# All rows sent ahead of the gate matrix, Wm and W1; norm vectors in one transfer; the first stage as lists of steps

**Trace summary.** One profiled execution on the slowest core, in us unless ns is written; L12 is line 12 of the kernel. 1 busy time (PEld: TensorE's weight loads), 2 busy tenths in 40 slices (PEclk: granted clock), 3 DMA queues, 4 the chain that ended last, 5 costly groups with the idle time before them and its releaser, 6 DMA issues.

```text
span 304.8 us, 7187 instructions; the slowest of 8 cores (300.6 to 304.8 us)
## 1 busy us (share of the span) xinstructions
PE 280.7 (92%) x1906; PEld 262.4 (86%) x1906; DVE 229.4 (75%) x617; ACT 123.7 (41%) x282; POOL 167.3 (55%) x316
## 2 busy tenths in 40 slices
PE   8499888889897999999999999999999998999992
PEld 7498658789897999999999999999989876789771
DVE  1587578987977688797796797697978787877565
ACT  3355865655032224414404205214142477564441
POOL 3154858787787686756746846437202034551073
PEclk9979999999998899999999999999999999999998
DMA  6999941000000000000000000000000000011001
GB/s 153 305 273 125 310 151 77 3 0 2 2 3 0 1 2 0 4 0 2 1 2 1 4 0 0 3 0 2 2 2 0 1 3 0 2 35 37 1 11 60
DMA packets 5702, 12.06 MB, mean 40 GB/s; under 512 B 800, under 2 KB 2976, under 8 KB 5536
## 3 DMA queue, kind: packets, MB, share of 16 engines
q1 hardware_dynamic: 5664, 11.61, 14.1%
HBM read 10.56 MB, written 1.05 MB: 38 GB/s over the span
## 4 chain that ended last, share of the span: by engine, by line
PE 63%; DVE 9%; issue 8%; POOL 7%; DMA 5%; SPq 3%; ACT 2%; DVEq 1%; POOLq 0%; ACTq 0%
PE b_X L106 26%; PE b_F L106 14%; PE c_S L106 7%; DMA x<-x_in 5%; PE c_Y L106 3%; PE c_T L1855 3%; DVE x L1822 2%; POOL b_rstd L1001 2%; DVE b_acc L1364 1%; SPq L283 1%; PE b_X L1478 1%; PE a_kvp L584 1%; PE b_X L1480 1%; PE b_X L1479 1%; PE c_T L106 1%
## 5 line engine op out<-in xcount | busy, mean ns | idle before, releaser
L106 PE MATMUL b_X<-w_lo,b_h2T_hi 128*128 128x384 f32 x224 | 71.7, 320 | 2.8 <-DVE b_acc L1364 2.6
L106 PE MATMUL b_X<-w_hi,b_h2T_hi 128*128 128x384 f32 x224 | 69.7, 311 | 0.0
L106 PE MATMUL b_X<-w_hi,b_h2T_lo 128*128 128x384 f32 x224 | 69.4, 310 | 0.0
L1364 DVE SCALAR_TENSOR_TENSOR b_acc<-b_X,b_mask,b_acc 128x384 f32<-128x384 f32 x112 | 59.7, 546 | 9.3 <-ACT b_acc L1169 5.1
L106 PEld LDWEIGHTS b_X<-w_lo,b_h2T_hi 128*128 128x128 f32 x224 | 42.6, 190 | 4.6 <-issue 4.2
L106 PEld LDWEIGHTS b_X<-w_hi,b_h2T_hi 128*128 128x128 f32 x224 | 42.6, 190 | 0.2
L106 PEld LDWEIGHTS b_X<-w_hi,b_h2T_lo 128*128 128x128 f32 x224 | 42.6, 190 | 0.0
L1731 POOL TENSOR_TENSOR x<-x,c_term 128x256 f32<-128x256 f32 x24 | 17.7, 737 | 23.9 <-ACT c_term L1771 21.5
L1141 ACT ACTIVATE b_u<-x,b_negmur,b_rstd 128x256 f32<-128x256 f32 x14 | 7.7, 594 | 33.3 <-POOL b_negmur L1032 33.3
L999 POOL TENSOR_SCALAR b_ve<-b_mv 128x2 f32<-128x2 f32 x24 | 6.3, 262 | 26.6 <-DVE b_mv L1248 25.2
L1001 POOL TENSOR_TENSOR b_rstd<-b_ve,minus_half 128x2 f32<-128x2 f32 x24 | 18.2, 757 | 3.6
(11 more groups left out here) (296 smaller groups left out, 864.0 us busy)
## 6 DMA issues: line engine op xcount, KB each, us to landing
x<-x_in SPq DMA_DIRECT2D x3, 512.0 KB, 9.5
raw_early<-Wkvq SPq DMA_DIRECT2D x4, 384.0 KB, 20.6
w_raw<-Wkvq SPq DMA_DIRECT2D x4, 384.0 KB, 12.7
w_raw<-xT_in SPq DMA_DIRECT2D x2, 512.0 KB, 11.2
wo_raw<-Wo SPq DMA_DIRECT2D x1, 1024.0 KB, 4.9
out<-x SPq DMA_DIRECT2D x4, 256.0 KB, 2.5
a_xT<-xT_in SPq DMA_DIRECT2D x2, 256.0 KB, 4.4
x<-x_in SPq DMA_DIRECT2D x2, 256.0 KB, 6.7
```

The source lines that it names most:

```text
L106: last = eng.matmul(out, a, b, start=(begin and i == 0), stop=(end and i == n - 1))
L1364: dve.scalar_tensor_tensor(out=acc[:, b % 2, i, 0:w], in0=expert_bank(k)[:, 0:w], scalar=mask[:, b % 2, i, e:e + 1], in1=acc[:, b % 2, i, ...
```

**Old kernel.**

| | us |
|---|---|
| time, median of 3 runs (lowest, highest) | 305.62 (305.29, 305.68) |
| the profiled execution | 306.37 |
| its span on the slowest core (core 4) | 304.8 |
| spans of cores 0 to 7 | 301.2, 301.3, 302.2, 300.6, 304.8, 300.7, 304.1, 301.1 |
| TensorE (PE) busy, slowest core | 280.7 (92%) |
| VectorE (DVE) busy | 229.4 (75%) |
| GpSimd (POOL) busy | 167.3 (55%) |
| ScalarE (ACT) busy | 123.7 (41%) |

**Reference program.**

```python
feat = jax.nn.elu(q) + 1.0                      # q = x @ Wq, also K; V = q / L
KV = jnp.einsum('nshd,nshv->nhdv', K, V)
Ksum = K.sum(axis=1)
Z = 1.0 / (jnp.einsum('nlhd,nhd->nlh', Q, Ksum) + ATTN_EPS)
msg = jnp.einsum('nlhd,nhdv,nlh->nlhv', Q, KV, Z) * L
msg = msg.reshape(B, L, D) @ Wm
x = x + _layernorm(msg, g1, b1)
mlp = jax.nn.relu(msg @ W1) @ W2
x = x + _layernorm(mlp, g2, b2)
...
logits = xn @ sn - jax.nn.sigmoid(gates)        # sn: sim_matrix, columns of unit length
q = jnp.einsum('tc,ecd,te->td', x, q_proj, m)   # k, v alike; m: the mask from the logits
scores = jnp.einsum('bqd,bkd->bqk', qh, kh) / jnp.sqrt(jnp.asarray(D, qh.dtype))
...
final = jnp.einsum('td,edc,te->tc', attn_out, o_proj, m * routing_weights)
```

**Change tried.** The loads of stage one are issued in another order: all blocks of xT and x first, then the gate matrix (sim) and gates, Wm, W1, W2. The four norm vectors (g1, g2, b1, b2) are one input of 1024 numbers, broadcast to 128 partitions in one transfer instead of four. Stage one is cut into named steps, queries and sums by halves of a block, and each engine runs them by a list of its own (PE_FIRST, DVE_FIRST, ACT_FIRST, POOL_FIRST). The lists of stages two and three are new as well, with the same steps in another order; two of them are shown here. The arithmetic stays the same.

```diff
+PE_FIRST = """project_q:0:0 project_q:0:1 project_q:1:0 project_q:1:1 values_keys:0:0 values_keys:0:1 project_q:2:0
+    project_q:2:1 fold_weights:0 sim_norms project_q:3:0 values_keys:1:0 project_q:3:1 values_keys:1:1
+    values_keys:2:0 fold_weights:1 turn_features values_keys:2:1 values_keys:3:0 values_keys:3:1 fold_weights:2
+    turn_kv den fold_gw:0 fold_gw:1 turn_scaled key_sums fold_g"""
+DVE_FIRST = """centre_wq split_near:0:0 wq_low stats_of:0:0 stats_of:0:1 moments:0 split_near:0:1 split_near:1:0 split_near:1:1
+    stats_of:1:0 stats_of:1:1 negatives:0:0 negatives:0:1 moments:1 features:0:0 features:0:1 stats_of:2:0
+    split_near:2:1 stats_of:2:1 moments:2 sim_square split_near:3:1 negatives:1:0 negatives:1:1 stats_of:3:0
+    features:1:0 stats_of:3:1 negatives:2:0 features:1:1 sim_sum moments:3 negatives:2:1 features:2:0 negatives:3:0
+    features:2:1 negatives:3:1 features:3:0 features:3:1 w2_low key_column masked_kv key_heads kvT_copy sim_split
+    den scaled_features gw_low:0 gw_low:1 f_low g_low"""
+ACT_FIRST = """split_high:0:0 wq_high split_high:0:1 split_high:1:0 split_high:1:1 scaled_queries:0:0 scaled_queries:0:1
+    exps:0:0 exps:0:1 split_high:2:0 split_high:2:1 scaled_queries:1:0 split_high:3:0 split_high:3:1
+    scaled_queries:1:1 exps:1:0 exps:1:1 scaled_queries:2:0 fold_copy:0 exps:2:0 scaled_queries:2:1 base:0 exps:2:1
+    scaled_queries:3:0 scaled_queries:3:1 gate_exp exps:3:0 exps:3:1 fold_copy:1 w2_high features_turned base:1
+    high_weights:0 fold_copy:2 gw_high:0 gw_high:1 f_high key_sums g_high"""
+POOL_FIRST = """triangle row_scales:0 order_tables base_scales:0 row_scales:1 split_low:2 split_low:3 base_scales:1 row_scales:2
+    row_scales:3 bias_sum sim_norm base_scales:2 key_diagonal:0 base_scales:3 sigmoid key_diagonal:1"""
...
+        def run(text, steps):
+
+            for name, _, parts in plan(text):
+                steps[name](*parts)
...
                 for k in range(n):
                     part = slice(k * BLOCK // n, (k + 1) * BLOCK // n)
                     sp.dma_start(xT(b)[:, :, part], t["xT_in"][:, b, :, part]).then_inc(xT_in[b][k], 16)
-                if b == NB - 1:
-                    sp.dma_start(wm[:, :, :], t["Wm"]).then_inc(wm_in, 16)
-                    sp.dma_start(w1[:, :, :], t["W1"]).then_inc(w1_in, 16)
                 for k in range(n):
                     part = slice(b * TILES + k * TILES // n, b * TILES + (k + 1) * TILES // n)
                     sp.dma_start(x[:, part, :], t["x_in"][:, part, :]).then_inc(x_in[b][k], 16)
-                if b == 0:
-                    sp.dma_start(sim[:, :, :], t["sim"]).then_inc(sim_in, 16)
-                    sp.dma_start(gates[:, 0, :], t["gates"].partition_broadcast(P)).then_inc(sim_in, 16)
+            sp.dma_start(sim[:, :, :], t["sim"]).then_inc(sim_in, 16)
+            sp.dma_start(gates[:, 0, :], t["gates"].partition_broadcast(P)).then_inc(sim_in, 16)
+            sp.dma_start(wm[:, :, :], t["Wm"]).then_inc(wm_in, 16)
+            sp.dma_start(w1[:, :, :], t["W1"]).then_inc(w1_in, 16)
             sp.dma_start(w2_raw[:, :, :], t["W2"]).then_inc(w2_in, 16)
-            for dst, name in ((t["g1b"], "g1"), (t["g2b"], "g2"), (b1b, "b1"), (b2b, "b2")):
-                sp.dma_start(dst[:, :], t[name].partition_broadcast(P)).then_inc(vec_in, 16)
+            sp.dma_start(t["vectors"][:, :], t["norms"].partition_broadcast(P)).then_inc(vec_in, 16)
             sp.dma_start(t["bias"][:, P:PAIR], t["pair_bias"]).then_inc(t["bias_in"], 16)
 
             for n in range(E):
...
-            row_scales(0)
-            row_scales(1)
-            split_low(2)
-            base_scales(0)
-            base_scales(1)
-            row_scales(2)
-            split_low(3)
-            row_scales(3)
-            base_scales(2)
-            base_scales(3)
-            pool.wait_ge(gate_dve, 1)
...
+            def bias_sum():
+                pool.wait_ge(vec_in, 16)
+                pool.tensor_tensor(t["b12"][:, :], t["vectors"][:, 2 * C:3 * C], t["vectors"][:, 3 * C:4 * C], ALU.add).then_inc(tables, 1)
+
+            run(POOL_FIRST, dict(triangle=triangle, order_tables=order_tables, row_scales=row_scales, base_scales=base_scales,
+                                 split_low=split_low, sim_norm=sim_norm, key_diagonal=key_diagonal, sigmoid=sigmoid, bias_sum=bias_sum))
 
...
+            def stats_of(b, k):
+                p = b % 2
+                dve.wait_ge(x_in[b][min(k, len(x_in[b]) - 1)], 16)
+                dve.wait_ge(mv_ready.sem, mv_ready.at(b - 2))
+                for i in (2 * k, 2 * k + 1):
+                    dve.bn_stats(stats[:, p, i, :], x[:, b * TILES + i, :]).then_inc(st_ready.sem, 1)
+
             def moments(b):
                 p = b % 2
-                for i in range(TILES):
-                    if i % 2 == 0:
-                        dve.wait_ge(x_in[b][min(i // 2, len(x_in[b]) - 1)], 16)
-                    dve.bn_stats(stats[:, p, i, :], x[:, b * TILES + i, :]).then_inc(st_ready.sem, 1)
-
                 dve.wait_ge(scale_steps.sem, scale_steps.at(b - 2))
...
-            split_high(0)
-            split_high(1)
-            for b in range(NB):
-                for bank in range(2):
-                    scaled_queries(b, bank)
-                for bank in range(2):
-                    exps(b, bank)
-                if b + 2 < NB:
-                    split_high(b + 2)
-                if b == 0:
-                    act.wait_ge(sim_in, 32)
-                    act.activation(gates[:, 1, :], gates[:, 0, :], ACT.Exp, scale=-1.0).then_inc(gate_act, 1)
-                if b == 1:
-                    fold_copy(0)
-            fold_copy(1)
-            act.wait_ge(w2_in, 16)
-            act.activation(t["w2_hi"][:, :, :], w2_raw[:, :, :], ACT.Copy).then_inc(w2_split, 1)
...
+            def project_q(b, k):
 
                 if b > 1:
                     pe.wait_ge(lo_ready.sem, lo_ready.at(b - 2))
-                for i in range(TILES):
-                    if i % 2 == 0:
-                        pe.wait_ge(lo_near.sem, lo_near.at(b, i // 2 + 1 if b == 0 else None))
-
-                        pe.wait_ge(q_copied.sem, q_copied.at(b - 2, i + 2))
+                pe.wait_ge(wq_split, 3)
+                pe.wait_ge(lo_near.sem, lo_near.at(b, k + 1 if b == 0 else None))
+
+                pe.wait_ge(q_copied.sem, q_copied.at(b - 2, 2 * k + 2))
+                for i in (2 * k, 2 * k + 1):
                     cols = slice(i * P, (i + 1) * P)
-                    last = product(pe, q_bank(b, i // 2)[:, i % 2, :],
+                    last = product(pe, q_bank(b, k)[:, i % 2, :],
                                    [((xT_hi[:, b % 2, hf, cols], xT_lo[:, b % 2, hf, cols]), (wq_hi[:, hf, :], wq_lo[:, hf, :]))
                                     for hf in range(2)])
-                    if i % 2:
-                        last.then_inc(q_done.sem, 1)
-
-            def values_keys(b):
-
-                for i in range(TILES):
-                    pe.wait_ge(feat_ready.sem, feat_ready.at(b, i // 2 + 1))
+                last.then_inc(q_done.sem, 1)
+
+            def values_keys(b, k):
+
+                pe.wait_ge(feat_ready.sem, feat_ready.at(b, k + 1))
+                for i in (2 * k, 2 * k + 1):
                     for half in range(2):
                         cols = slice(half * P, (half + 1) * P)
                         last = pe.matmul(kvp[:, half, 0:V1], feat[:, b * TILES + i, cols], q[:, b % 2, i, half, :],
                                          start=(b == 0 and i == 0), stop=(b == NB - 1 and i == TILES - 1))
-                last.then_inc(kv_read.sem, 1)
+                if k == 1:
+                    last.then_inc(kv_read.sem, 1)
...
-            pe.wait_ge(wq_split, 3)
-            project_q(0)
-            sim_norms()
-            project_q(1)
-            values_keys(0)
-            project_q(2)
-            fold_weights(0)
-            values_keys(1)
-            project_q(3)
-            values_keys(2)
-            fold_weights(1)
-            turn_features()
-            values_keys(3)
-            fold_weights(2)
-            pe.wait_ge(ks_steps, 2)
...
+            run(PE_FIRST, dict(project_q=project_q, sim_norms=sim_norms, values_keys=values_keys, fold_weights=fold_weights,
+                               turn_features=turn_features, turn_kv=turn_kv, den=den, fold_gw=fold_gw, turn_scaled=turn_scaled,
+                               key_sums=key_sums, fold_g=fold_g))
...
-PE_START = """hidden:0 hidden:1 message mlp:0 f_transpose+1 mlp:1 hidden+1:0 hidden+1:1 message+1 f_transpose+2 mlp+1:0
-    h2_transpose mlp+1:1 expert:0 expert:1 hidden+2:0 expert:2 expert:3 message+2 expert:4 hidden+2:1 expert:5
-    expert:6 expert:7 mlp+2:0 expert:8 mlp+2:1 expert:9 expert:10 expert:11 f_transpose+3 h2_transpose+1 expert:12
+PE_START = """hidden:0 hidden:1 message mlp:0 f_transpose+1 mlp:1 message+1 hidden+1:0 hidden+1:1 f_transpose+2 mlp+1:0
```

(181 more changed lines are left out.)

257 lines of the change are left out of this document (116 added, 141 removed).

**Forecast.** The prediction took stage one's slowest core as bound by arrivals and latency, with TensorE bounding the middle. 305.6 less 2.6 for an earlier stage two, and zero for the later lists, gave 303.0 us, between 299.8 and 306.2.

**Effect.** The kernel now needs 1.5% less time.

| | before | after |
|---|---|---|
| time, median, timed together (lowest, highest) | 305.65 us (305.29, 306.84) | 301.24 us (300.92, 306.10) |
| ratio after / before, 95% interval | | 0.9846 [0.9811, 0.9880] |
| profiled execution | 306.37 us | 306.1 us |
| spans of its cores, lowest to highest | 300.6 to 304.8 us | 297.2 to 304.6 us |

The kernel became 4.4 us faster. Times in this document are medians over all executions, and ratios compare fast executions alone, since some executions take several per cent longer, mostly with the cores of one die at a lower granted clock. So the stages are compared on core 5 and the slowest core is read beside it.

A forecast was written before the change was run, and what follows sets the result against it.

The forecast's parts named there:

- I take 2.6 us as the shift of the slowest core: Start of stage two: the slowest core begins 2.6 us sooner, as core 5 did with the same program.
- the rows that were no longer held back: Stage one loads: with 768 KB (Wm and W1) no longer ahead, the last block's rows land about 2.5 us earlier.
- The strongest way to the other side: Stage one: late Wm holds up the last block's queries some 2 us, about 307.5 us; chance of slower 0.18.
- The term that was counted as zero: New lists of the two later stages: zero gain, with 2 us of uncertainty either way.

**Why the time came out in the range, and the sum did not hold.**

**The main cause.** The changed kernel spends 254.8 us from the start of its second stage to the end, where the kernel before spent 258.1 us. These 3.3 us come from the new lists of stages two and three, part of them only together with the new stage one. With those lists alone the two stages took 256.0 us, and the time fell by 0.8% (ratio 0.9917 [0.9871, 0.9964]). With the new stage one alone they took 258.0 us, and the time did not measurably move (0.9977 [0.9921, 1.0032]). Together they are worth 1.1 us more than their sum.

**The step that failed: "I take 2.6 us as the shift of the slowest core".** The prediction took Wm and W1 from ahead of the last rows and expected stage two to start 2.6 us sooner. With the loads alone changed it started 8.8 us later on the earliest core (51.3 us instead of 42.5) and 9.4 us later on the latest (55.4 instead of 46.0), and the kernel was 3.1% slower. VectorE's fixed order made stage one wait 9.3 to 12.7 us for the gate matrix and the gates, 12 KB that the new order put behind the rows. Of the loads that are overtaken the prediction asked only of Wm who waits for it. With the lists of stage one laid out for that order the loss is repaid, and little more: over the compared executions of one session the median span of a core was 302.0 us before and 301.4 us with the new stage one, whose later stages differ by 0.1 us.

**Why the rows that were no longer held back did not start stage two sooner.** This link of the prediction held: the last rows landed at 22.0 to 28.0 us over the cores before, at 20.5 to 24.0 us with the loads alone changed, and at 20.9 to 25.0 us in the changed kernel. But what they overtook landed later: the gates at 7.5 to 10.9 us before and at 22.1 to 26.3 us in the changed kernel, Wm at 18.5 to 21.9 us and at 23.1 to 27.9 us. In the chain of the changed kernel the rows are replaced by the last transposed block (landed at 23.02 us on core 0) and on core 1 by Wm (27.84 us). The Trainium skill, "DMA: Bandwidth & Descriptors", section "Why a DMA increments its semaphore by 16 and not by 1", says that a transfer counts as landed only when all the engines that carry it, which finish independently, are done. No run here shows how the engines that carry one transfer finished. What the traces show is the landing: with the loads alone changed, the 4 KB of the gates, issued at 10.94 us behind the rows, landed 14.18 us later.

**The strongest way to the other side was a real one.** The prediction said that Wm, now behind all rows, could hold up TensorE by some 2 us. In the profiled execution of the changed kernel it did, on the slowest core: TensorE waited 2.5 us for Wm (1.5 and 0.8 us on two other cores), and the granted clock, 0.89 in the stretch with that wait, was 0.77 in the 10 us after it. That core started stage two at 49.6 us, 3.6 us after the latest core of before, and the execution took 306.1 us although its later stages were 3.3 us shorter. The wait had the forecast size, but it was not the whole price. A core that waited 1.5 us for Wm and kept a granted clock of 1.00 went from there to stage two in 18.9 us (27.46 to 46.4); the core with the longer wait took 21.7 us (27.98 to 49.64) for the same steps. That the clock makes this difference is argued from the row of four matmuls that took 1.08 us there instead of 0.63. In the three other executions the slowest span was 299.4 to 299.9 us, so the rival did not set the median.

**The term that was counted as zero.** The prediction counted nothing for the new later lists, since TensorE is nearly full in the middle. The middle is full: 94.80 of 94.80 us in both kernels. But the first 60 us of stage two had 6.3 us of idle TensorE, and the sums of the windows show 1.4 us of it gone; the last blocks and the start of the attention give another 1.1 us, and the rest is not seen as idle time. The prediction looked at TensorE's idle time between 20 and 50 us, and did not put the same question to the filling and emptying of the second stage.

**Why the number was near all the same.** The time fell by 4.4 us against the 2.6 us that were forecast. 3.3 us are the later stages. The remaining 1.1 us would have to be an earlier start on the slowest core. That quantity scatters: in the compared executions of the unchanged kernel in one session the slowest span ran from 302.3 to 306.5 us (median 304.9), and with the new stage one alone from 301.7 to 305.6 us (median 303.3). That points the same way, but the interval of that ratio holds no change as well, and no run here settles whether this last part is an effect of the change. Much of the scatter goes with the granted clock. Leaving out the kernel with the loads alone changed, 11 of the 64 cores profiled have a mean granted clock of 0.70 to 0.83 between 30 and 40 us, and they start stage two at 47.5 to 51.6 us; the other 53 have 1.00 there and start at 41.4 to 46.9 us. It was luck that a gain that the prediction counted as zero took the place of one that mostly did not come.

**No single order explains the lists.** The largest wait that the new order of VectorE removes, 1.64 us, was taken away on its own by putting two combine steps ahead of the routing: stage two stayed at 195.4 us, since ScalarE's wait for the routing mask took 1.1 us in its place. With the lists of the last blocks alone new, stage two gained 0.4 us of the 1.8 us that all lists of stage two bring on the old stage one. Which of the lists' orders make the gain together stays open.

**What to carry to other kernels.**

Before a load is moved back, list the steps that need it and where they stand in each engine's fixed order: here a wait for 12 KB that were sent later made the kernel 3.1% slower, with every step where it was. Look for idle time of the bounding engine in the filling and the emptying of each pipeline, and count reordered lists there as a term of the sum. Measure a stage from its own first operation on each core: that was steady to about 0.2 us on most cores, where the time of the slowest of eight cores hid a gain of 1.9 us.

**What the runs showed of the hardware.**

With four broadcasts of 1 KB rows to 128 partitions the rate of all transfers fell for some us, and with one of 4 KB rows it did not. Rates of the transfers over 60 us in 40 slices, core 5, in GB/s: with four broadcasts (the new later lists on the old stage one) and with one (the changed kernel).

```profile
GB/s 0 146 275 198 137 248 373 371 202 270 333 396 426 359 127 78 82 125 188 287 307 335 315 324 307 134 39 164 415 120 0 0 0 0 11 5 0 0 0 0
```

```profile
GB/s 0 150 195 213 355 377 180 161 257 344 423 169 136 215 330 325 283 253 206 219 299 291 305 361 240 88 8 98 415 186 0 0 0 0 5 11 0 0 0 0
```

From 21 to 27 us the first moves 78 to 127 GB/s, and the second 253 to 330 GB/s. The changed kernel with the old order of loads moved 198 to 345 GB/s in the same slices. All cores agree: in the five kernels with four broadcasts the lowest slice between 21 and 30 us is 28 to 112 GB/s on each of 40 cores, and in the four kernels with one transfer, of either order of loads, 169 to 267 GB/s on each of 32. So the dip goes with the four broadcasts, and not with the order. What it costs in time is not shown, since no run changes the vectors alone.

On this one queue a small transfer took longer the more stood ahead of it: the 4 KB of the gates landed 6.2 us after their issue when they stood behind block 0, and 14.6 us behind all rows (core 5 of the same two kernels; 3.6 to 7.0 us over the cores of the kernel before, 12.0 to 16.1 us over those of the changed kernel).
